# Batch-norm statistics of a four-layer network: patches loaded by half, products in half-step turns, one mixing product for both moments

### Which function is being tuned?

```python
# x = x + L0(group_norm(x)),  group norm: 32 groups of 6 channels per image
h = relu(x_normalised)
y = conv3x3(h, dw_w, dilation=2, feature_group_count=192)     # one channel at a time
z = einsum("nchw,oc->nohw", y, pw_w)                          # 192 -> 192
mean, var = z.mean((0, 2, 3)), z.var((0, 2, 3))               # over all 32 images
out = (z - mean) * rsqrt(var + 1e-5) * gamma + beta
```

### Which lines change?

The buffer of patches gets the job as an outer index, and so does its layout in memory. A step's patches are loaded by two DMAs of 384 KB (3072 bytes for each partition), one for each job; the load of job j of step s waits only until job j of step s - 7 is convolved. TensorE takes turns: job 0 of the convolution, the first half of the Gram products (two of the four slots), job 1, the second half. `mix` uses one matrix of 0.5/128 for both moments, with two products of 16 columns in place of four of 8, and L456 becomes a multiplication by a tile of signs (-1 for the first moment, 1 for the second). The padding and the readers of the buffer follow the new layout. Two small memsets for the signs come first on VectorE.

```diff
-        patches = sb("patches", [P, BUFFERS, IMAGES, CHUNK, PATCHES])
+        patches = sb("patches", [P, BUFFERS, JOBS, IMAGES, GROUP, PATCHES])
-        mean_mix = sb("mean_mix", [P, 2, 64])
+        mean_mix = sb("mean_mix", [P, 64])
+        signs = sb("signs", [P, 2, 2 * SETS])
...
         def arrived(eng, s):
-            eng.wait_ge(patches_in[s % BUFFERS], 16 * (s // BUFFERS + 1))
+            eng.wait_ge(patches_in[s % BUFFERS], 16 * JOBS * (s // BUFFERS + 1))
...
+            def load_patches(s, j):
+                sp.dma_start(patches[:, s % BUFFERS, j], chunks[s // CHUNKS, s % CHUNKS][:, j]).then_inc(patches_in[s % BUFFERS], 16)
...
             for s in range(BUFFERS, STEPS):
-
-                sp.wait_ge(conv_made, JOBS * (s - BUFFERS + 1))
-                sp.dma_start(patches[:, s % BUFFERS], chunks[s // CHUNKS, s % CHUNKS])\
-                    .then_inc(patches_in[s % BUFFERS], 16)
+                for j in range(JOBS):
+
+                    sp.wait_ge(conv_made, JOBS * (s - BUFFERS) + j + 1)
+                    load_patches(s, j)
...
-            def gram(s):
+            def gram(s, j):
                 q = s // CHUNKS - 1
-                if s % CHUNKS == 0:
+                if s % CHUNKS == 0 and j == 0:
...
-                for n in range(SLOTS * (s % CHUNKS), SLOTS * (s % CHUNKS + 1)):
+                from_slot = SLOTS * (s % CHUNKS) + SLOTS // JOBS * j
+
+                for n in range(from_slot, from_slot + SLOTS // JOBS):
...
-                ins.then_inc(gram_made, 1)
+                if j == JOBS - 1:
+                    ins.then_inc(gram_made, 1)
...
-                for moment in range(2):
-                    to = slice(2 * SETS * moment, 2 * SETS * (moment + 1))
-                    for half_rows in (slice(0, 64), slice(64, 128)):
-                        ins = pe.matmul(mix_ps[half_rows, to], mean_mix[:, moment, :], mv[:, d % 2, moment, :], start=True, stop=True)
+                for half_rows in (slice(0, 64), slice(64, 128)):
+                    ins = pe.matmul(mix_ps[half_rows, 0:4 * SETS], mean_mix[:, :], mv[:, d % 2, :, :].rearrange("p m k -> p (m k)"),
+                                    start=True, stop=True)
...
             for s in range(-LEAD, STEPS + CHUNKS):
-                if 0 <= s < STEPS:
-                    convolution(s)
-                if s >= CHUNKS:
-                    gram(s)
+                for j in range(JOBS):
+                    if 0 <= s < STEPS:
+                        convolution(s, j)
+                    if s >= CHUNKS:
+                        gram(s, j)
...
-                dve.tensor_copy(group[:, d % 2, :, :], mix_ps[:, 0:4 * SETS].rearrange("p (c k) -> p c k", c=2)).then_inc(copied, 1)
+                dve.tensor_tensor(group[:, d % 2, :, :], mix_ps[:, 0:4 * SETS].rearrange("p (c k) -> p c k", c=2), signs[:, :, :], ALU.mult)\
+                    .then_inc(copied, 1)
```

More of the change, by code:

```diff
@@ L152, in convolution_layer @@
         raw_x = sb("raw_x", [P, own, TILES, 8, 6])
-        spare = patches[:, :, :, :, :].rearrange("p b i c n -> p (b i c n)")
+        spare = patches[:, :, :, :, :, :].rearrange("p b j i c n -> p (b j i c n)")
         y_before = y[:, 0, :, :].rearrange("p n c -> p (n c)")
@@ L181, in convolution_layer @@
             sem(n) for n in ("turned", "turned_read", "z_made", "combined", "own_seen", "stored"))
-        loads = [(toeplitz, "toeplitz"), (mean_mix[:, :, :], "mean_mix"), (affine[:, :, :], "affine")]
+        loads = [(toeplitz, "toeplitz"), (mean_mix[:, :], "mean_mix"), (affine[:, :, :], "affine")]
         weights = [(weights_ab, "weights_ab"), (weights_bc, "weights_bc"), (weights_ac, "weights_ac"), (ident, "ident")]
@@ L200, in patch_columns @@
         def patch_columns(s, image, g):
-            return patches[:, s % BUFFERS, image, GROUP * g:GROUP * (g + 1), :].rearrange("p c n -> p (c n)")
+            return patches[:, s % BUFFERS, g, image, :, :].rearrange("p c n -> p (c n)")
         def set_of(s, image, g):
@@ L220, in _ @@
         def _(sp):
+            def load_patches(s, j):
+                sp.dma_start(patches[:, s % BUFFERS, j], chunks[s // CHUNKS, s % CHUNKS][:, j]).then_inc(patches_in[s % BUFFERS], 16)
             for s in range(BUFFERS):
-                sp.dma_start(patches[:, s], chunks[s // CHUNKS, s % CHUNKS]).then_inc(patches_in[s], 16)
+                for j in range(JOBS):
+                    load_patches(s, j)
                 if s < len(loads):
@@ L262, in _ @@
                 for s in (2 * d, 2 * d + 1):
-                    pool.memset(patches[96:128, s % BUFFERS, :, :, OUTER], OUTSIDE).then_inc(padded, 1)
+                    pool.memset(patches[96:128, s % BUFFERS].rearrange("p j i c n -> p (j i c) n")[:, :, OUTER], OUTSIDE).then_inc(padded, 1)
                 pool.wait_ge(padded, 2 * d + 2)
@@ L324, in _, with convolution @@
             pe.wait_ge(prepared, 2)
[L326 to L341, removed]
-            def gram(s):
+            def convolution(s, j):
+                b = JOBS * s + j
+                if j == 0:
+                    pe.wait_ge(normalised_dve, len(ON_DVE) * s + JOBS)
+                else:
+                    pe.wait_ge(normalised_dve, len(ON_DVE) * (s + 1))
+                    pe.wait_ge(normalised_act, len(ON_ACT) * (s + 1))
+                if s >= 2:
+                    pe.wait_ge(read_act, JOBS * (s - 2) + j + 1)
+                for c in range(GROUP):
+                    for image in range(IMAGES):
+                        ins = pe.matmul(conv_ps[64 * image:64 * image + 64, b % BANKS, PATCHES * c:PATCHES * (c + 1)],
+                                        toeplitz[:, CHUNK * (s % CHUNKS) + GROUP * j + c, :],
+                                        patches[:, s % BUFFERS, j, image, c, :], start=True, stop=True)
+                ins.then_inc(conv_made, 1)
+            def gram(s, j):
                 q = s // CHUNKS - 1
-                if s % CHUNKS == 0:
+                if s % CHUNKS == 0 and j == 0:
                     pe.wait_ge(read_act, JOBS * s)
@@ L433, in _ @@
             dve.memset(ones[:, :], 1.0)
+            dve.memset(signs[:, 0, :], -1.0)
+            dve.memset(signs[:, 1, :], 1.0)
             dve.memset(gram_sum[:, :], 0.0)
@@ L2173, in convolution_params @@
     a, b, c = (w[n * third:(n + 1) * third] for n in range(3))
-    mean_mix = np.zeros((P, 2, P // 2), np.float32)
-    mean_mix[:, 0], mean_mix[:, 1] = -0.5 / P, 0.5 / P
+    mean_mix = np.full((P, P // 2), 0.5 / P, np.float32)
     return {
@@ L2189, in patches_of @@
 def patches_of(x):
-    half, chunk = SIDE // 2, 12
+    half, chunk, job = SIDE // 2, 12, 6
     v = x.reshape(BATCH // 2, 2, CH // chunk, chunk, half, 2, half, 2)
@@ L2196, in patches_of @@
     v = np.stack([v[:, :, :, :, :, :, m:m + half:2] for m in MEMBERS])
-    v = v.transpose(1, 3, 0, 5, 2, 4, 6, 8, 7)
-    return np.ascontiguousarray(v).reshape(BATCH // 2, CH // chunk, P, 2, chunk, 64)
+    v = v.reshape(v.shape[:4] + (chunk // job, job) + v.shape[5:])
+    v = v.transpose(1, 3, 0, 6, 4, 2, 5, 7, 9, 8)
+    return np.ascontiguousarray(v).reshape(BATCH // 2, CH // chunk, P, chunk // job, 2, job, 64)
 def build(nc, x, patches, out, par):
```

### What does the profiler show before the change?

One profiled execution on the slowest core, in us unless ns is written; L12 is line 12 of the kernel. 1 busy time (PEld: TensorE's weight loads), 2 busy tenths in 40 slices (PEclk: granted clock), 3 DMA queues, 4 the chain that ended last, 5 costly groups with the idle time before them and its releaser, 6 DMA issues. The chain is left out here.

```text
span 2544.1 us, 66325 instructions; the slowest of 8 cores (2515.8 to 2544.1 us)
## 1 busy us (share of the span) xinstructions
PE 2064.4 (81%) x27596; PEld 1446.7 (57%) x27596; DVE 1825.4 (72%) x3782; ACT 1375.0 (54%) x1993; POOL 616.2 (24%) x1555
## 2 busy tenths in 40 slices
PE   3789999999898999675766779878999987865766
PEld 3789898988898955365544332333322332265644
DVE  4667666676677446565667699999999998665465
ACT  3666666666666412134432476767777777425523
POOL 4776676777677400000000000000000000000000
PEclk9999999999999989887778799999999999988778
DMA  8777777777777623252132100103122216762142
GB/s 281 251 243 243 240 246 237 242 247 240 242 249 244 192 91 133 102 178 100 63 113 102 50 13 21 58 9 137 38 77 69 93 40 205 224 193 100 36 139 100
DMA packets 112122, 373.83 MB, mean 147 GB/s; under 512 B 10064, under 2 KB 23120, under 8 KB 107856
## 3 DMA queue, kind: packets, MB, share of 16 engines
q1 hardware_dynamic: 104912, 357.01, 42.6%
q10 hardware_dynamic: 6912, 12.59, 1.3%
HBM read 306.21 MB, written 63.36 MB: 145 GB/s over the span
## 5 line engine op out<-in xcount | busy, mean ns | idle before, releaser
L311 ACT ACTIVATE stat_y<-stat_conv_ps,stat_rstd 128x384 f32<-128x384 f32 x512 | 443.3, 956 | 304.7 <-PE stat_conv_ps L338 301.8
L338 PE MATMUL stat_conv_ps<-stat_patches,held 128*64 128x64 f32 x12288 | 441.1, 225 | 63.2 <-issue 58.0
L338 PEld LDWEIGHTS stat_conv_ps<-stat_patches,held 128*64 128x64 f32 x12288 | 418.8, 139 | 67.5 <-issue 60.6
L354 PE MATMUL stat_gram_ps<-stat_y 128*64 128x193 f32 x2048 | 382.7, 329 | 4.9 <-issue 4.8
L355 PE MATMUL stat_gram_ps<-stat_y 128*64 128x129 f32 x2048 | 360.7, 275 | 1.3 <-issue 1.2
L445 DVE BATCH_NORM_STATS2 stat_raw<-stat_patches 128x6 f32<-128x192 f32 x1024 | 290.6, 347 | 27.6 <-DMA stat_patches<-patches 27.2
L290 POOL TENSOR_TENSOR stat_rstd<-stat_var,stat_half 64x4 f32<-64x4 f32 x256 | 304.7, 1190 | 18.1
L470 DVE TENSOR_SCALAR stat_patches<-stat_patches,stat_group 128x384 f32<-128x384 f32 x768 | 304.8, 455 | 0.0
L356 PE MATMUL stat_gram_ps<-stat_y 128*64 128x65 f32 x2048 | 286.7, 222 | 2.8 <-issue 2.8
L354 PEld LDWEIGHTS stat_gram_ps<-stat_y 128*64 128x64 f32 x2048 | 257.8, 137 | 10.3 <-issue 10.1
L356 PEld LDWEIGHTS stat_gram_ps<-stat_y 128*64 128x64 f32 x2048 | 253.8, 137 | 2.1 <-issue 2.1
(11 more groups left out here) (328 smaller groups left out, 4269.8 us busy)
## 6 DMA issues: line engine op xcount, KB each, us to landing
stat_patches<-patches SPq DMA_DIRECT2D x256, 768.0 KB, 5.4
held<-after SPq DMA_DIRECT2D x20, 768.0 KB, 8.2
held<-after SPq DMA_DIRECT2D x5, 3072.0 KB, 14.8
f_again<-after SPq DMA_DIRECT2D x16, 768.0 KB, 5.6
after<-wkv_h ACTq DMA_DIRECT2D x48, 256.0 KB, 2.0
wkv_h_again<-after SPq DMA_DIRECT2D x14, 768.0 KB, 7.7
held<-L_toeplitz SPq DMA_DIRECT2D x1, 6144.0 KB, 23.8
held<-x SPq DMA_DIRECT2D x3, 2048.0 KB, 16.7
```

Source lines behind the costliest of these rows:

```text
L311: act.activation(to, of, ACT.Identity, scale=deviations(s, j)).then_inc(read_act, 1)
L338: ins = pe.matmul(conv_ps[64 * image:64 * image + 64, b % BANKS, PATCHES * c:PATCHES * (c + 1)], toeplitz[:, CHUNK * (s % CHUNKS) + GROUP ...
L354: pe.matmul(bank[0:64, 0:CH + 1], here[:, 0:B3], here, start=first, stop=final, skip_group_check=True)
```

### How long did it take before?

| | us |
|---|---|
| runs shown, median (lowest to highest) | 2541.25 (2540.5 to 2572.85) |
| the profiled execution | 2545.85 |
| its span on the slowest core, core 3 | 2544.1 |
| spans of all cores | 2515.8 to 2544.1 |
| busy on core 3: TensorE, VectorE, ScalarE, GpSimd | 2064.4, 1825.4, 1375.0, 616.2 |

### What was expected?

POOL's chain, 5.93 us a double, was the floor, with 75 us of code waits above: 117 x 5.83 = 682, plus 24, is 706 us for 769, -63; with -1 elsewhere 2545.85 becomes 2482, median 2477, range 2450 to 2530.

### Did it help?

Change in run time: -1.8%.

The changed kernel takes 2496.87 us in the median against 2542.16 us of the kernel before in the same comparison. The ratio is 0.9821, with a 95% interval of 0.9802 to 0.9840: 1.8% less, about 45 us (41 to 50 us by the interval). Predicted were 2477 us in a range of 2450 to 2530, and faster by over 2% had been given 0.54 against 0.42 for within 2%. Medians here are of all runs of a kernel; ratios leave disturbed runs out, so I compare by ratios.

The account below looks back on a forecast made before the run.

Parts of the forecast that it names:

- The bound and the floor: First layer's statistics: POOL's serial chain sets each double's floor, 5.93 us before and 5.83 us after the change.
- the price of the mix: Four mixing records for eight save 0.11 us a double in TensorE's work and POOL's chain; alone 13 us.
- The 75 us above the floor: First layer's statistics: 75 of 769 us are TensorE waiting at block boundaries for code that arrives late.
- The price of a small packet: Patch loads: a 3072-byte packet takes 158 ns, so a step costs an engine 2.53 us in place of 2.42.
- The third rival: Patch loads: packets dearer than 205 ns bound the step; at 219 ns, 51 us more, 2592 us or above; chance 0.05.
- What the half loads do to the code's wait: Code packets wait behind one DMA's part, now at most 0.63 us: 1.8 us less at worst, 0.9 on average.
- The first rival: DMA queues: the code packet waits as long as before, only the mix pays, 13 us, 2528 us; chance 0.25.
- How much of the stops stays: First layer's statistics: 24 of 75 us stay, about a quarter as longer stops and 5 us for busier DMA engines.
- the "issue" waits of L338 below 20 us: Sign that the prediction is right: TensorE's code stops ahead of the convolutions, 58.0 us before, fall below 20 us.
- the 5 us for busier engines: First layer's statistics: the part of the 24 us kept that was allowed for busier DMA engines.
- Half-step turns at nothing: TensorE's order: costed at nothing, bounds -2.4 us to +0.08 us a double, or +9 us.
- the likeliest case: Code waits mostly gone: 2477 us, from 2453 (all 75 us go) to 2500 (only a third goes); chance 0.58.

Follow-up runs that it names:

- halves_together: The changed kernel, but both half loads of a step are issued at the same moment; ratio 0.9907 to the kernel before.
- turns_mix: The changed kernel with its turns and new mix, but one load of 768 KB a step; ratio 0.9909 to the kernel before.
- halves_only: The kernel before with only the loads in halves, old mix, both jobs and then all Gram products; ratio 0.9896.

### Why the prediction held, and where it did not

**The bound and the floor.** The prediction put the floor at POOL's chain and its new value at 5.83 us; undisturbed doubles are 5.82 to 5.84 us, and without traffic the mean is 5.836. POOL waits for nothing but its own moments, as shown above. The step held (its sign, TensorE waiting a few tenths of a us for POOL at most mixes, does not show in the waits, as records cover it), and with it the price of the mix: 0.11 us a double, 13 us predicted, 14.5 us measured alone (9 to 20).

**The 75 us above the floor are waits for code.** Held, and now shown: take the traffic away and they vanish, and before, each stop of core 3 ends 2.2 to 3.2 us after a code packet starts. By the mean over the cores they are 69 us.

**The price of a small packet.** 158 ns were predicted from 2 KB and 6 KB packets, 166 ns measured on the slowest core. That is 0.13 us more engine time a step than forecast, so the engines are at 0.86, as forecast for faster doubles than came. The third rival, small packets as the bound, is out at 128 partitions for each DMA.

**What the half loads do to the code's wait.** This is the step that failed in its mechanism. The prediction said that the code waits behind the part of one DMA that is on its engine, so that 1.8 us go in the worst case. `halves_together` has the short parts and gains nothing by the ratio, and 5 us by the mean double of its six cores at full clock, against `turns_mix`. What helps is that the two times 384 KB are not issued at one moment. The first rival, "the code packet waits as long as before", had this side of the truth: it is nearly right for halves that are issued together and wrong for halves that are issued 0.7 us apart or more. The Trainium skill's "DMA: Bandwidth & Descriptors", Queues, rings and completion order, lets an engine drain some 9 to 17 descriptors from a ring before it switches. That short parts alone bring little would fit a turn that is counted across DMAs; the runs do not show the count.

**How much of the stops stays.** The prediction kept 24 us of 75. The stops in the changed kernel cost 117 x 0.303 = 35 us on the mean of the cores, and 117 x (6.207 - 5.836) = 43 us on core 2. This is the term of the sum that was mis-sized, by 11 to 19 us: the stage is 726 us on core 2 where 706 were forecast, and the median is 20 us above the forecast of 2477. Of its signs, the "issue" waits of L338 below 20 us and doubles of 6.03 us on average did not come; they are 27.3 us and 6.14 us, and about half of the doubles, not most, are near 5.83 us. The profiled execution is only 10 us above its forecast (2491.7 for 2482), and that is luck: core 3, the slowest before, spent 1682.1 us outside the stage, and core 2, the slowest now, 1670.1 us, where the means over the cores are 1668.7 and 1667.5. The term was drawn from the part's length, which is not what counts most. Whether the 5 us for busier engines were too few, no run shows by itself.

**Half-step turns at nothing.** Wrong, in the good direction. With the kernel before they pay 8 to 15 us, through fewer stops and not through TensorE's work, which the timeline shows unchanged at 24 records in the same 0.7 us. Beside the halves and the mix they pay about 5 us. The two misses partly cancel: the halves alone leave 40 us of stops (`halves_only`) and not 24, and the turns, which were to bring nothing, take 5 of them off. Part of the forecast's nearness is this luck.

**The chances.** Faster by over 2% was given the larger share, 0.54, and the time came out 0.2 points short of it, in the case that was given 0.42. About half of the stops went, where the likeliest case had put two thirds.

### What carries over to other kernels?

Read the "issue" stops of an engine against the instruction queue: an engine that runs some 300 records in 6 us lives on its code, and a large load that is issued at one moment can make the next block late, even where no data is ever late and the DMA engines are at 0.74. Test it by shrinking the loads and leaving all instructions in place; that gives the floor in one run. Then spread the bytes in time, as splitting alone did little here, and keep all 128 partitions in each DMA. Where a kernel's order of work decides when its loads are issued, that order can cost or save stops too.

### What did the runs show of the hardware that was not expected?

A DMA of fewer partitions makes each packet dearer. With 128 partitions a 6144-byte packet takes 302 ns on the mean; with 64 partitions 422 and 426 ns, in two kernels with different timing. With 3072-byte packets the same split took the patch queue from 83.7% to 94.0% of the engines in a stage that moved slightly less (179.14 against 183.05 MB in 740 us). Why is open; no run looked at which engine writes which partitions.

Patch layout in memory did not matter at this size: 166 ns with gaps of 3072 bytes, 165 ns without.
